# Second expert layer of a fused network: every second head takes its query groups from long to short, and a head's keys and values are projected apart from its queries

**Profile.** The page is one execution under the profiler, slowest core; times in us unless marked ns, Lnnn a source line. Parts: engine busy times, 40 slices in busy tenths (PEclk is TensorE's granted clock), DMA queues, the critical chain, the costliest instruction groups (busy, mean ns, idle before and its releaser), DMA issues. The chain is left out here.

```text
span 5246.6 us, 81951 instructions
## 1 busy us (share of the span) xinstructions
PE 4519.9 (86%) x29008; PEld 2590.4 (49%) x29008; DVE 3401.7 (65%) x5380; ACT 2904.8 (55%) x4561; POOL 1136.8 (22%) x1938
## 2 busy tenths in 40 slices
PE   7778878867999989999899998999949886785998
PEld 3666667853333333333333333333328884574665
DVE  8876578855666446664566645566459986787554
ACT  6644467645555646556465564555536664564555
POOL 6100000013321133211332123443200000002555
PEclk9999989988999979999799997999979998897999
DMA  2750124410000000000000000000024420392000
GB/s 89 258 210 0 65 97 160 149 47 1 1 1 1 1 1 1 1 1 1 1 1 1 1 1 1 1 1 1 1 82 175 160 96 13 124 334 88 0 0 16
DMA packets 33685, 285.75 MB, mean 54 GB/s; under 512 B 5989, under 2 KB 14069, under 8 KB 16810
## 3 DMA queue, kind: packets, MB, share of 16 engines
q1 hardware_dynamic: 33450, 282.82, 14.6%
HBM read 280.71 MB, written 2.10 MB: 54 GB/s over the span
## 5 line engine op out<-in xcount | busy, mean ns | idle before, releaser
L2075 DVE TENSOR_REDUCE l1f_pm<-banks 128x1 f32<-128x512 f32 (+3 forms) x2304 | 1365.4, 641 | 709.9 <-PE banks L1734 426.7
L1876 ACT ACTIVATE l1f_PT<-banks 128x512 f32<-128x512 f32 (+3 forms) x2304 | 1134.3, 563 | 878.1 <-PE banks L1760 673.2
L1776 PE MATMUL banks<-l1f_PT,l1f_V 128*64 128x512 f32 (+3 forms) x4608 | 1067.8, 586 | 0.0
L1734 PE MATMUL banks<-l1f_kT,l1f_qT 96*128 96x512 f16 (+3 forms) x2304 | 807.5, 387 | 30.8 <-DVE l1f_pm L2075 28.6
L1760 PE MATMUL banks<-l1f_qT,l1f_kT 99*128 99x512 f16 (+3 forms) x2304 | 694.6, 368 | 23.1 <-ACT l1f_PT L1876 20.0
L1776 PEld LDWEIGHTS banks<-l1f_PT,l1f_V 128*64 128x64 f32 x4608 | 286.6, 139 | 506.1 <-issue 253.5
L1734 PEld LDWEIGHTS banks<-l1f_kT,l1f_qT 96*128 96x128 f16 x2304 | 227.4, 100 | 509.4 <-DVE l1f_pm L2075 296.4
L1760 PEld LDWEIGHTS banks<-l1f_qT,l1f_kT 99*128 99x128 f16 x2304 | 215.9, 98 | 308.1 <-ACT l1f_PT L1876 180.6
L1342 PE MATMUL banks<-l1g_R,l1a_PT 128*128 128x129 f32 x2048 | 260.9, 282 | 32.5 <-ACT l1a_PT L1273 23.0
L1342 PE MATMUL banks<-l2g_R,l2a_PT 128*128 128x129 f32 x2048 | 257.9, 279 | 31.9 <-ACT l2a_PT L1273 28.0
L1342 PEld LDWEIGHTS banks<-l1g_R,l1a_PT 128*128 128x128 f32 x2048 | 243.8, 195 | 47.0 <-ACT l1a_PT L1273 30.3
(11 more groups left out here) (449 smaller groups left out, 7958.7 us busy)
## 6 DMA issues: line engine op xcount, KB each, us to landing
l0a_tiles<-adjT_dram SPq DMA_DIRECT2D x32, 2048.0 KB, 7.8
l1a_tiles<-adj_dram SPq DMA_DIRECT2D x32, 2048.0 KB, 7.8
l2a_tiles<-adj_dram SPq DMA_DIRECT2D x32, 2048.0 KB, 7.8
l3a_tiles<-adjT_dram SPq DMA_DIRECT2D x32, 2048.0 KB, 7.9
l3f_w<-L_ffn_w_dram SPq DMA_DIRECT2D x2, 1364.0 KB
out_dram<-x_nat SPq DMA_DIRECT2D x1, 2048.0 KB, 8.7
l2f_w<-L_ffn_expert_w_dram SPq DMA_DIRECT2D x3, 384.0 KB, 5.1
l0f_w<-L_ffn_W_dram SPq DMA_DIRECT2D x1, 1024.0 KB, 5.7
```

What stands on the lines that cost most here:

```text
L1734: last = nc.tensor.matmul(bank[:, 0:width], h.qT[0:STACK, u // QS % QBUFS, e, r * P:(r + 1) * P], h.kT[0:STACK, n % 2, c * GW:c * GW + wid ...
L1776: last = nc.tensor.matmul(core.psum[OUT][ee * VW:(ee + 1) * VW, lo:GW], h.V[:, n % 2, j, :], h.PT[:, k % SLOTS, ee, lo:GW], start=(j == 0) ...
L1876: nc.scalar.activation(h.PT[:, k % SLOTS, ee, lo:GW], core.psum[b % SCORE_BANKS][:, lo:GW], ACT.Exp, scale=ROOT).then_inc(s["exped"], 1)
L2075: nc.vector.tensor_reduce(h.pm[:, r, c:c + 1], ring_bank(x)[:, 0:width], AX.X, ALU.max).then_inc(s["m_read"], 1)
```

**Old kernel.**

- median of three runs: 5243.27 us
- the profiled execution's own time: 5248.43 us
- its span: 5246.6 us
- mean granted TensorE clock over the span: 0.934
- TensorE (matmul) busy: 4519.9 us, 86%
- VectorE busy: 3401.7 us, 65%
- ScalarE busy: 2904.8 us, 55%
- the layer of the change (its attention and mixing): about 1170 to 3874 us of the span

**Reference program.**

```python
sx = jnp.einsum('bsh,ndh->bnsd', x, hl_w) + hl_b[None, :, None, :]     # n = 4 heads, d = 32, s = 4096
pad = sx == 0
q = jnp.einsum('bnsd,neod->bneso', sx, wq)                             # e = 4 query sets
k = jnp.einsum('bnsd,nod->bnso', sx, wk)
v = jnp.einsum('bnsd,nod->bnso', sx, wv)
scores = jnp.einsum('bnesd,bntd->bnest', q, k) * d ** 0.5 + causal
att = jax.nn.softmax(scores, axis=-1)
qkv = jnp.einsum('bnest,bntd->bnesd', att, v)
qkv = jnp.where(pad[:, :, None], 0.0, qkv)
...
gs = jax.nn.softmax(jnp.einsum('bnsf,nef->bnse', out, gate_w) + gate_b[None, :, None, :], axis=-1)
mixed = jnp.einsum('bnsed,bnse->bnsd', out.reshape(b, nh, s, ne, d), gs)
hn = layernorm(mixed + resid, ln_g, ln_b)
fx = jnp.transpose(hn, (0, 2, 1, 3)).reshape(b, s, h).reshape(b, s, nh, d)
hx = jax.nn.relu(jnp.where(pm, 0.0, fx @ fc1_w.T + fc1_b))
hx = jnp.where(pm, 0.0, hx @ fc2_w.T + fc2_b)
hx = layernorm(hx + fx, fnorm_g, fnorm_b)
fout = hx.reshape(b, s, h)
fg = jax.nn.softmax(fout @ fgate_w.T, axis=-1)
return (fout.reshape(b, s, nh, d) * fg[..., None]).reshape(b, s, h)
```

**Patch.** Heads 1 and 3 take groups 7 to 0 instead of 0 to 7 (`order` and `place`), so that the order of group lengths over the layer is 0..7, 7..0, 0..7, 7..0. The projection is split: `keys(st)` holds `X`, the key projection and `V` of a group, `queries(p)` the four query projections of the group that comes at place `p`. Keys of head 1 are put into places 3 to 6, those of head 2 into places 9 to 12, those of head 3 into places 19 to 22, two groups at a place; queries stay two places ahead. The projected rows and their halves get more buffers (`sxs` 2 to 16, `sx` and `kept` 4 to 16), to be kept until a head's last query group. The mixing goes through the groups in the order of the last head, 7 to 0; the head outputs `fx` take over the buffer `core.xn`, and `hx` becomes a single buffer of one group.

```diff
-QBUFS, XBUFS = 3, 4
+QBUFS, XBUFS = 3, 2 * G
...
-        self.sxs = sb("sxs", [STACK, 2, GW], FP16)
+        self.sxs = sb("sxs", [STACK, XBUFS, GW], FP16)
...
-        self.fx = sb("fx", [P, T, D])
-
+        self.fx = core.xn
+        self.hx = sb("hx", [P, GT, D])
...
-        self.units = [(n, sg, e) for n in range(HEADS) for sg in range(G) for e in range(QS)]
+        self.order = [n * G + (i if n % 2 == 0 else G - 1 - i) for n in range(HEADS) for i in range(G)]
+        self.place = {st: p for p, st in enumerate(self.order)}
+        self.units = [(st // G, st % G, e) for st in self.order for e in range(QS)]
...
-        def projection(st):
-            return [("X", st)] + [("Q", st, e) for e in range(QS + 1)] + [("V", st)]
+        def keys(st, gap):
+            return [("X", st)] + [None] * gap + [("Q", st, QS), ("V", st)]
+
+        def queries(p):
+            return [("Q", self.order[p], e) for e in range(QS)] if p < STEPS else []
+
+        keys_in = {0: [2, 3], 1: [4, 5], 2: [6, 7]}
+        for n in range(1, HEADS):
+            for i in range(G):
+                keys_in.setdefault((n - 1) * G + (3 if n % 2 else 1) + i // 2, []).append(n * G + i)
...
-            if e == 0 and w // 2 + 2 < STEPS:
-                coming += [projection(w // 2 + 2)[0], None, None, None] + projection(w // 2 + 2)[1:]
+            if e == 0:
+                p = w // 2
+                wanted = [keys(st, 3) for st in keys_in.get(p, [])]
+                for piece in wanted[:1] if p < 2 else wanted:
+                    coming += piece
+                coming += queries(p + 2)
+                if p < 2:
+                    coming += wanted[1]
...
-                        projected += piece[0] == "V"
+                        projected += piece[0] == "Q" and piece[2] == QS - 1
...
-                        pe.wait_ge(s["qk_split"], (QS + 1) * (u // QS + 1))
+                        pe.wait_ge(s["qk_split"], sch.needed[u // QS])
...
-                        pe.wait_ge(s["v_in"], w // 2 + 1)
+                        pe.wait_ge(s["v_in"], sch.order[w // 2] + 1)
...
-                        dve.wait_ge(s["z_done"], st - XBUFS + 1)
+                        dve.wait_ge(s["z_done"], (head(st) - 1) * G)
```

More of the change, by code:

```diff
@@ L1584, in maxima @@
                     turned += 1
-        for st in range(2):
-            ev.extend(projection(st))
+        for p in range(2):
+            ev.extend(keys(p, 0) + queries(p))
         projected = 2
@@ L1630, in __init__ @@
             self.rank[x] = seen[x[0]]
+        self.needed = [max([self.rank["Q", st, e] for e in range(QS)] +
+                           [self.rank["Q", k, QS] for k in range(st // G * G, st + 1)]) for st in self.order]
         self.dve_events = list(ev)
@@ L1682, in heads_stage @@
                 "S": s["h2_read"], "U": s["hxT_in"], "W": s["fg_read"]}
-    group = lambda g: slice(g * GT, (g + 1) * GT)
+    last_group = lambda g: sch.order[STEPS - G + g] % G
+    group = lambda g: slice(last_group(g) * GT, (last_group(g) + 1) * GT)
     by_head = lambda ap: ap.rearrange("p t (n d) -> p (t n) d", d=HD)
@@ L1715, in _ @@
                     w = h.wqs[:, head(st), e, :, :] if e < QS else h.wks[:, head(st), :, :]
-                    nc.tensor.matmul(bank[0:STACK, :], w.rearrange("r k o -> r (k o)"), h.sxs[:, st % 2, :],
+                    nc.tensor.matmul(bank[0:STACK, :], w.rearrange("r k o -> r (k o)"), h.sxs[:, st % XBUFS, :],
                                      start=True, stop=True).then_inc(s["qk_sums"], 1)
@@ L1809, in _ @@
                     for r in range(GT):
-                        last = nc.tensor.transpose(bank[:, r * P:(r + 1) * P], h.fx[:, g * GT + r, :], core.ident[:, :])
+                        last = nc.tensor.transpose(bank[:, r * P:(r + 1) * P], h.fx[:, last_group(g) * GT + r, :], core.ident[:, :])
                     last.then_inc(s["fx_turned"], 1)
@@ L1830, in _ @@
                     for r in range(GT):
-                        last = nc.tensor.transpose(bank[:, r * P:(r + 1) * P], core.xn[:, g * GT + r, :],
+                        last = nc.tensor.transpose(bank[:, r * P:(r + 1) * P], h.hx[:, r, :],
                                                    core.ident[:, :])
@@ L1850, in _ @@
                     nc.scalar.activation(h.sx32[:, st % 2, :], ring_bank(x)[0:STACK, :], ACT.Identity, bias=bias)
-                    nc.scalar.activation(h.sxs[:, st % 2, :], ring_bank(x)[0:STACK, :], ACT.Identity,
+                    nc.scalar.activation(h.sxs[:, st % XBUFS, :], ring_bank(x)[0:STACK, :], ACT.Identity,
                                          bias=bias).then_inc(s["sx_high"], 1)
@@ L1855, in _ @@
                     lo = 2 * HD if e < QS else HD
-                    dst = h.qT[0:STACK, st % QBUFS, e, :] if e < QS else h.kT[0:STACK, head(st) % 2, cols(st)]
+                    dst = h.qT[0:STACK, sch.place[st] % QBUFS, e, :] if e < QS else h.kT[0:STACK, head(st) % 2, cols(st)]
                     act.wait_ge(s["qk_sums"], sch.rank[x])
@@ L1928, in _ @@
                     st = x[1]
-                    low = h.sxs[2 * HD:STACK, st % 2, :]
+                    low = h.sxs[2 * HD:STACK, st % XBUFS, :]
                     pool.wait_ge(s["sx_high"], st + 1)
@@ L1935, in _ @@
                     lo = 2 * HD if e < QS else HD
-                    dst = h.qT[lo:lo + HD, st % QBUFS, e, :] if e < QS else h.kT[lo:lo + HD, head(st) % 2, cols(st)]
+                    dst = h.qT[lo:lo + HD, sch.place[st] % QBUFS, e, :] if e < QS else h.kT[lo:lo + HD, head(st) % 2, cols(st)]
                     pool.wait_ge(s["qk_high"], sch.rank[x])
@@ L1953, in _ @@
                     _, st, piece = x
+                    sx = h.sx[:, sch.order[st] % XBUFS, :, :]
                     g, mixed, sums, hn = h.gs[:, st % 2, :, :], h.mixed[:, :, :, :], h.sums[:, :, :], h.hn[:, :, :]
@@ L1973, in _ @@
                         pool.drain()
-                        nc.gpsimd.tensor_tensor(hn, hn, h.sx[:, st % XBUFS, :, :], ALU.add)
+                        nc.gpsimd.tensor_tensor(hn, hn, sx, ALU.add)
                         pool.drain()
@@ L1996, in _ @@
                         pool.drain()
-                        nc.gpsimd.tensor_tensor(h.fx[:, tiles(st), head(st) * HD:(head(st) + 1) * HD], hn,
+                        nc.gpsimd.tensor_tensor(h.fx[:, tiles(sch.order[st]), head(st) * HD:(head(st) + 1) * HD], hn,
                                                 rows(h.lnb[:, :], GT), ALU.add)
@@ L2009, in _ @@
                     _, g, piece = x
-                    hx, ysum, scale = by_head(core.xn[:, group(g), :]), h.ysum[:, :, :], h.yscale[:, :]
+                    hx, ysum, scale = by_head(h.hx[:, :, :]), h.ysum[:, :, :], h.yscale[:, :]
                     if piece == 0:
@@ L2082, in _ @@
                     w = x[1]
-                    st, e = w // 2, w % 2 * 2
+                    st, e, kept = w // 2, w % 2 * 2, h.kept[:, sch.order[w // 2] % XBUFS, :, :]
                     po = ring_bank(x)[:, :].rearrange("p (r e w) -> p r e w", r=GT, w=VW)
@@ L2093, in _ @@
                     dve.drain()
-                    nc.vector.tensor_tensor(a, a, h.kept[:, st % XBUFS, :, :].unsqueeze(2).broadcast_to([P, GT, 2, HD]),
+                    nc.vector.tensor_tensor(a, a, kept.unsqueeze(2).broadcast_to([P, GT, 2, HD]),
                                             ALU.mult)
@@ L2124, in _ @@
                     dve.drain()
-                    nc.vector.tensor_tensor(hn, hn, h.sx[:, st % XBUFS, :, :], ALU.add)
+                    nc.vector.tensor_tensor(hn, hn, h.sx[:, sch.order[st] % XBUFS, :, :], ALU.add)
                     dve.drain()
@@ L2142, in _ @@
                     dve.drain()
-                    nc.vector.tensor_tensor(h.fx[:, tiles(st), head(st) * HD:(head(st) + 1) * HD], hn,
+                    nc.vector.tensor_tensor(h.fx[:, tiles(sch.order[st]), head(st) * HD:(head(st) + 1) * HD], hn,
                                             rows(h.lnb[:, :], GT), ALU.add).then_inc(s["z_done"], 1)
@@ L2174, in _ @@
                     g = x[1]
-                    bank, hx, fx = ring_bank(x), core.xn[:, group(g), :], h.fx[:, group(g), :]
+                    bank, hx, fx = ring_bank(x), h.hx[:, :, :], h.fx[:, group(g), :]
                     dve.wait_ge(s["h2_sums"], g + 1)
@@ L2194, in _ @@
                     g = x[1]
-                    hx = core.xn[:, group(g), :]
+                    hx = h.hx[:, :, :]
                     dve.wait_ge(s["fg_exp"], g + 1)
```

**Outcome.** The edit hardly moved the run time (+0.24%).

The changed kernel takes 5258.69 us (median of 9 runs, 5254.93 to 5259.93) against 5247.47 us for the kernel before in the same series: a ratio of 1.0024, 95% interval 1.0016 to 1.0033. It is slower by about 0.2%. The profiled execution took 5259.93 us with a span of 5258.2 us, 11.6 us longer than before.

A forecast was written before the change was run, and what follows sets the result against it. TensorE was taken as the limit in long groups, starved at head boundaries. Gaining 78 us at boundaries against 52 us net cost at the end, 5243 - 78 + 52 = 5217, stated as 5219 us, range 5178 to 5262.

The forecast's parts named there:

- middle boundary: Where two sets of short groups come back to back: 45 us of loss left, since fewer projections fall into those groups.
- What limits: Touched layer: TensorE is the limit while long groups run, 192 exponentials in 200 us at a granted clock of 0.97.
- the three boundaries: Where one head ends and the next begins with short groups: 41 us lost at each, 123 us in all.
- maxima that may not run ahead: At head boundaries: maxima may not pass the projected groups, so none fill TensorE; 40 exponentials in 100 us.
- The strongest way to the other side: Middle boundary loses 82 us, gain falls to 41 us, end costs full 67 us: 5269 us; slower given 0.24.
- The end: After the attention: groups 2, 1, 0 finish last, about three mixings run alone, 106 us, 67 more than before.
- mixing work: Within the attention: some 15 us of mixing leave it for the end, making the end's net cost 52 us.
- the two other boundaries: The two head boundaries that become long to long, with keys already there: their loss, put at 41 us each, goes.

**Why the prediction was wrong.**

The prediction was 5219 us (5178 to 5262) and faster. The change took 5258.7 us, inside the range only because the range was wide, and it is slower, by a ratio of 1.0024 (1.0016 to 1.0033).

**The main cause of the measured outcome** is that the order from long to short gives back more than it brings, at two places. With the projection split but every head from 0 to 7 the kernel took 5231.2 us, 18 us less than the kernel before (ratio 0.997). Turning only head 1 round on top of that costs 12 us (5243.0 us), turning only head 3 round costs 23 us (5254.1 us), and both together, the change, 27 us (5258.7 us); that 12 and 23 make more than 27 is within the intervals of the ratios (about 5 us to each side). The cost of head 1 is a middle boundary with twice the short groups, which loses 50 us more where the first boundary gives 38; the cost of head 3 is 64 us of mixings that run alone at the end, for 39 us less before it.

**What limits, right; the reason, in part.** The prediction said that TensorE is the limit in long groups and starves at the three boundaries, at granted clocks of 0.62 and 0.76. Call loss the length of a stretch minus TensorE's busy time times its granted clock. By this measure the two boundaries that became long to long lost 53 and 58 us before and 10 and 5 us after. The prediction put a boundary at 41 us; the two gave 43 and 53 us. Sound, and a little low. Its reason for the starving, maxima that may not run ahead, is not borne out at the middle boundary of the new order: there, with queries projected earlier, a lead that falls to 26 blocks lost the same 84 us as one that falls to 58. The old boundaries were not tried for it.

**The middle boundary, wrong: this is the step that failed.** The prediction left 45 us of loss there, as if two sets of short groups cost hardly more than one, "since fewer projections fall into those groups". By the same measure the middle went from 66 to 106 us, 41 us more, the price of a whole boundary where 4 us were allowed. The kernel with only head 1 turned loses 107 us there, so it comes from that order and not from the end. The keys had indeed left the short groups, but each group still needs its queries just before its maxima, and these pass TensorE, ScalarE and GpSimd in turn: in the change TensorE stood 13.5 us at the middle boundary waiting for GpSimd's part of a query. With queries projected one place earlier the middle lost 84 us, and the kernel took 5219.1 us, ratio 0.9947; with the maxima in that kernel held to the lead that they have in the change, still 84 us, no such wait is named there any more, and the kernel took 5227.2 us, ratio 0.9975. So the shown part of this cost, 22 us, is queries that are asked for as soon as they are projected, not a lead of the maxima that is too short. The other 18 us above the old boundary are not explained by a run.

**The strongest way to the other side was the right one.** The prediction named it: the middle costs one whole boundary more and the end 67 us, 5269 us. Both came close to true (41 and 64 us more), its time is 10 us off, and it should have been the main case: a boundary from short to short holds twice the short groups, and nothing in the rows said that these would go faster.

**The end, right.** The prediction had 106 us for three mixings alone and 67 us more than before. From the start of the last exponential to the last addition it is 107.6 us against 43.4 us, 64 us more. The prediction counted from a step that comes some microseconds later, the transposition of the last output (39 us before the change); from there it is 101 us, 5 us less than forecast. A mixing on GpSimd took 29.5 us where 33 us were estimated, the last one 23.1 us where 26 us were read.

**Two terms were missing.** The first 600 us of the layer lose 100 us instead of 85 us; head 0's keys come earlier there and head 1's are projected too, and no run parts the two. And the last head's short groups stall: TensorE waited 8.9 us at one place for a query part that stood behind a mixing in GpSimd's order.

**The sum.** Forecast: 78 us gained at the boundaries, 15 us of mixing work out of the attention, 67 us lost at the end. Measured: 43 + 53 - 41 = 55 us at the boundaries and 15 us lost at the start; the last exponential comes 55 us earlier where 93 us were forecast, and the end takes 64 us more. The layer is 9 us longer in the profiled execution. The 40 us of the first two terms leave 15 us of the 55, as much as was forecast for the mixing work, but no row shows that term by itself. So against the forecast the middle cost 37 us more than allowed and the start 15 us that had no term, the two other boundaries brought 14 us more, and the end cost 3 us less. That two boundaries brought more than expected was luck, and it hid part of the miss at the middle.

**What stays open.** Putting the last head's short groups into its middle (7, 5, 3, 1, 0, 2, 4, 6) made the end 40 us shorter and the attention 40 us longer (5259.4 us, ratio 1.0034 to the kernel before, interval 1.0021 to 1.0046, so no better than the change). So no run shows an order that hides the serial mixings, and how much of the short groups' loss is their own chain of small steps and how much the mixings between them was not separated. Nor did a run put the earlier queries into the order from 0 to 7, so how much of their gain is owed to the new order is not known.

**What to carry to other kernels.**

Reversing every second loop does not remove the short steps, it moves them: count where they go, and price two short runs in a row as two until a row says otherwise. Look at what the last steps leave behind: here work that trails each step had been hidden by the long last group and stood bare behind a short one, 64 us for 39 us gained. Where one engine waits in order for an operand that goes through several engines, issue its making one whole step earlier; here that was worth 26 us by the ratios and 32 us by the medians in the same order of groups, and 40 us together with a longer lead of the maxima, where 24 us had been hoped of the reversal.

**What the runs showed of the hardware that was not expected.**

GpSimd's power (line 2049 of the kernel after) of 16 numbers in each partition takes 2.91 us, longer than a multiplication of 512 (1.05 us) in the same mixing. The mixings' elementwise steps are dearer there than on VectorE, which does the same multiplications and additions for the last group. The tile's instructions in the kernel after (count, then minimum, median and maximum ns of one):

```profile
L2054 POOL TENSOR_TENSOR l1f_hx<-l1f_hx,l1f_ng x7: 1260/1262/1268, 3369.4 to 3850.0; 128x512 f32<-128x512 f32 x7
...
L2186 DVE TENSOR_TENSOR l1f_hx<-l1f_hx,l1f_ng x1: 692/692/692, 3874.0 to 3874.0; 128x512 f32<-128x512 f32 x1
```

That is a factor of 1.8. The Trainium skill, "GPSIMD Engine Reference", in its opening paragraphs, calls this engine the wrong choice for ordinary elementwise arithmetic, where the Vector engine is "roughly 2×" faster; the trace agrees, with 1262 against 692 ns. The multiplication by the scale, 1047 against 693 ns, gives 1.5. At this layer's end, where the steps of a mixing stand one behind the other, a mixing with its normalization on GpSimd took 29.5 us and the last one, with all of it but the power on VectorE, 23.1 us.
